# Sixteen-head attention: the value product of a step issued before that step's first tiles instead of after them

## What was changed

`values(m - 1)` is issued at place k = 0 of step m, behind the scores of that place and ahead of its tiles. The tiles of k = 0 come behind it and are followed at once by those of k = 1. Nothing else differs: the same matmuls with the same operands and the same waits, and the programs of the other engines stay as they are. Where k = 0 has no tile, the order is what it was. Within the part of the phase that has tiles, k = 0 has one in the steps m = 1, 2, 4, 5, 6, 7, 9, 11, 13 and 15 (two at m = 2 and m = 5).

```diff
--- before.py
+++ after.py
@@ -950,7 +950,7 @@
                                             ins = nc.tensor.matmul(PS[:, a, :], qs[1 - par][rows, slot, t * P:(t + 1) * P], ks[1 - par][rows, slot, :],
                                                                    start=True, stop=True)
                                         ins.then_inc(s_s1, 1)
-                                    if "cur" in has and k == 1 and m:
+                                    if "cur" in has and k == 0 and m:
                                         values(m - 1)
                                     for name in tiles_of(m, k, has):
                                         tile(name)
```

## What the kernel has to compute

```python
Q, K, V = (_lora_linear(x, W, b, A, B).reshape(N, S, 16, 16) for each of q, k, v)   # N = 32, S = 512
energy = jnp.einsum('nqhd,nkhd->nhqk', Q, K) / jnp.sqrt(16.)
attn = jax.nn.softmax(energy, axis=-1)
out = jnp.einsum('nhqk,nkhd->nqhd', attn, V).reshape(N, S, 256)
x = _layernorm(x + _lora_linear(out, Wo, bo, Ao, Bo))
# second layer: layernorm, local attention in windows of 64 (8 heads), routing of 128 and 256
# positions to a full attention, sum, layernorm
```

## The kernel as it stood

| | |
|---|---|
| three runs | 4763.51 to 4774.12 us, median 4773.85 |
| profiled execution | 4765.55 us, span 4763.8 us |
| PE busy | 4317.6 us (91%), 27192 matmuls |
| VectorE (DVE) busy | 3185.0 us (67%) |
| ScalarE (ACT) busy | 2464.9 us (52%) |
| GpSimd (POOL) busy | 1297.2 us (27%) |
| value product, line 804 | 4096 matmuls |
| stretch 200 to 3300 us | PE busy 2978.92 of 3100 us, granted clock 1.00 |

### Its profile

One profiled execution on the slowest core, in us unless ns is written; L12 is line 12 of the kernel. 1 busy time (PEld: TensorE's weight loads), 2 busy tenths in 40 slices (PEclk: granted clock), 3 DMA queues, 4 the chain that ended last, 5 costly groups with the idle time before them and its releaser, 6 DMA issues. The chain is left out here.

```text
span 4763.8 us, 76928 instructions
## 1 busy us (share of the span) xinstructions
PE 4317.6 (91%) x27192; PEld 2655.4 (56%) x27192; DVE 3185.0 (67%) x6303; ACT 2464.9 (52%) x5279; POOL 1297.2 (27%) x1367
## 2 busy tenths in 40 slices
PE   3799999999999999999999999999998439999998
PEld 1255555555555555555555555555555328888887
DVE  3567766676677766666776667777763566666666
ACT  0355555555555555555555555555555514444443
POOL 1022222222222222222222222222221113443433
PEclk8899999999999999999999999999999669999998
DMA  3222222122221222222222222222100011222221
GB/s 107 81 63 72 72 72 63 63 63 69 70 70 63 63 63 68 74 63 63 70 70 77 63 63 63 70 70 70 59 22 23 6 58 47 78 71 71 78 63 63
DMA packets 192662, 307.38 MB, mean 65 GB/s; under 512 B 40416, under 2 KB 80288, under 8 KB 192288
## 3 DMA queue, kind: packets, MB, share of 16 engines
q1 hardware_dynamic: 192288, 302.48, 20.2%
HBM read 182.52 MB, written 117.70 MB: 63 GB/s over the span
## 5 line engine op out<-in xcount | busy, mean ns | idle before, releaser
L693 DVE TENSOR_REDUCE nmax<-PS 128x2 f32<-128x1024 f32 x1024 | 1252.6, 1223 | 563.2 <-PE PS L950 563.0
L584 ACT ACTIVATE probs<-PS 128x1024 f32<-128x1024 f32 x1024 | 1048.1, 1024 | 663.8 <-PE PS L937 663.2
L531 POOL TENSOR_TENSOR pl_own<-pl_own,recl 128x768 f32<-128x768 f32 x192 | 281.6, 1467 | 1103.7 <-DVE recl L757 1103.7
L804 PE MATMUL PS<-probs,vx 128*17 128x512 f32 x4096 | 541.3, 600 | 0.0
L937 PE MATMUL PS<-qs,ks 50*128 50x512 f32 x2048 | 514.7, 498 | 15.9 <-ACT probs L584 13.0
L950 PE MATMUL PS<-ks,qs 48*128 48x512 f32 x2048 | 442.8, 428 | 65.7 <-DVE nmax L693 47.7
L563 ACT ACTIVATE pl_own<-PS,nml 128x256 f32<-128x256 f32 (+1 forms) x768 | 336.6, 449 | 116.7 <-DVE nml L702 59.8
L937 PEld LDWEIGHTS PS<-qs,ks 50*128 50x128 f32 x2048 | 193.0, 183 | 323.0 <-issue 233.1
L1249 ACT ACTIVATE ph<-PS,nmh 128x257 f32<-128x257 f32 x256 | 118.3, 475 | 314.0 <-DVE nmh L1280 314.0
L950 PEld LDWEIGHTS PS<-ks,qs 48*128 48x128 f32 x2048 | 197.8, 189 | 140.7 <-DVE nmax L693 100.1
L901 PEld LDWEIGHTS PS<-ident,pl_own 128*128 128x128 f32 x1344 | 141.7, 142 | 233.9 <-ACT xn L563 94.6
(11 more groups left out here) (232 smaller groups left out, 8924.8 us busy)
## 6 DMA issues: line engine op xcount, KB each, us to landing
parts_d<-parts SPq DMA_DIRECT2D x256, 256.0 KB, 2.0
qs<-parts_d SPq DMA_DIRECT2D x768, 64.0 KB, 2.2
ks<-parts_d SPq DMA_DIRECT2D x768, 64.0 KB, 2.2
xT_s<-in_xT_dram SPq DMA_DIRECT2D x32, 512.0 KB, 3.8
xn<-in_x_dram SPq DMA_DIRECT2D x32, 512.0 KB, 4.0
norm_d<-xn SPq DMA_DIRECT2D x32, 512.0 KB, 2.6
light_d<-x SPq DMA_DIRECT2D x32, 512.0 KB, 3.5
norm<-norm_d SPq DMA_DIRECT2D x32, 512.0 KB, 5.0
```

What stands on the lines that cost most here:

```text
L531: nc.gpsimd.tensor_tensor(wide, wide, recl[:, h, 0:3].rearrange("p (j a) -> p j a", a=1) .broadcast_to([P, 3, 2 * P]), ALU.mult).then_inc( ...
L584: nc.scalar.activation(probs[:, 2 * (n % 3):2 * (n % 3) + 2, :], PS[:, 2:4, :], ACT.Exp).then_inc(s_p, 1)
L693: nc.vector.reduce_max(top[:, u // 2 % 4, u % 2, :], PS[:, 0:2, :], AX.X, negate=True).then_inc(s_max, 1)
L804: ins = nc.tensor.matmul(PS[32 * r:32 * r + W1, PV_BANK, :], vx[par][:, t, 4 * hg + r, :], probs[:, 2 * ((32 * curs + 2 * m + r // 2) % 3) ...
```

## Measured

The edit hardly moved the run time (-0.36%).

The kernel takes 4752.22 us (median of six runs, 4750.52 to 4768.87) where the kernel before takes 4773.68 us on the same chip: 21.5 us less, ratio 0.9964 with a 95% interval of 0.9952 to 0.9976. It is faster, by about half of what was forecast, and lies inside the range that was given for it; the forecast of 4733 us is 19 us too low. The profiled execution is the slowest of the six, 4768.87 us with a span of 4767.1 us and a mean granted clock of 0.959, so the two profiles are compared phase by phase and not by their spans.

What follows compares the result with a forecast made beforehand. TensorE was taken to set the time, busy 2978.92 of 3100 us. Savings of 1.6 us in each of 31 phases, 50 us, less losses in waits, left about 41 us: 4733 us predicted, range 4710 to 4768 us.

Steps and rivals of the forecast that it cites:

- TensorE's stream closes up: On TensorE, removing switches between kinds of work saves time at several steps; no matmul and no wait is removed.
- a wait of 0.17 us for GpSimd: At m = 15, the value product also fills TensorE's wait for GpSimd's normalisation, 0.17 us a phase.
- The forecast's sum: Per phase: 0.66 us at m = 5, 6, 7, 0.8 us at m = 1, 2, 9, 15, 0.17 us wait; together 1.6 us.
- The estimated 0.2 us at m = 9: At m = 1, 2, 9 and 15, a similar saving of 0.2 us each was estimated, 0.8 us together.
- a gain of 0.22 us: At m = 5, 6 and 7, local projection tiles issued back to back save 0.22 us per pair, 0.66 us a phase.
- the test of the delay: At m = 2, the output projection's 0.98 us delay fits VectorE's 1.13 us between layer norm scaling and eviction of v.
- To count nothing for m = 4: At m = 4, 11 and 13 the second tile or what follows waits for another engine anyhow, so no gain.
- some tenth or fifth: Share of the 50 us saving over 31 phases expected to be lost in waits, leaving about 41 us.
- the 50 us of the sum: Whole kernel: 1.6 us saved in each of 31 phases, before the loss in waits.

## Afterwards

### Why the prediction was half right

- The main cause of the measured gain is what was forecast: TensorE's stream closes up where the value product no longer stands between two tiles of other work. The first stage runs in phases of 16 steps m; in the phases that can be compared (28, those before the pipeline drains) a pair of local projection tiles and the value product take 0.20 and 0.23 us less (m = 6 and 7), the place at m = 2 0.19 us, the one at m = 1 0.15 us, and m = 15, where the value product also fills a wait of 0.17 us for GpSimd, 0.35 us. That is 1.12 us a phase in five steps. A phase in which TensorE's clock stayed at full went from 112.02 to 111.05 us, 27 us over 28 phases; the kernel went from 4773.68 to 4752.22 us, 21.5 us.

- The forecast's sum had 1.6 us a phase, and 0.6 us of it were not there. The estimated 0.2 us at m = 9 came out as 0.00: the second transposes end earlier, and the next scores then wait 0.17 us for ScalarE's exponential. At m = 4 and m = 5, where nothing and a gain of 0.22 us were counted, the three intervals between scores together grew by 0.16 us. The small rest lies in m = 1. (The 0.22 us itself was taken as 3.18 less 2.95 us, which is 0.23 us; nothing hangs on it.)

- The step that failed is the test of the delay. The forecast held the later output projection of m = 2 for harmless, since a delay of 0.98 us "just fits" in the 1.13 us that VectorE had free behind the layer norm's scaling. It looked at the scaling against VectorE's next work, and that did fit, with 0.56 us left. It left out who else stands behind the delayed work. GpSimd computes the layer norm's scale factors and splits the next sequence's Q and K after them in the same program, so the splitting came later by over 1 us against the scores, and onto VectorE's dot products (line 783): 1.53 us for one instead of 0.41 us, mean 0.893 instead of 0.606 us. The maximum behind them came late, and the scores of step 4 waited 0.78 us instead of 0.18 us. With the value product of m = 2 put back alone, the mean is 0.608 us, the wait is 0.2 us again, the three intervals of m = 4 and m = 5 are 0.23 us shorter than before instead of 0.16 us longer, and the kernel takes 4738.48 us against 4775.34 us. With the value product moved at m = 2 alone it takes 4787.69 us, slower than before. With GpSimd's splitting cut to an eighth of its columns the dot products take 0.43 us and the wait is gone.

- The Trainium skill ("SBUF — State Buffer", section "SBUF: two separate sides") says that VectorE and GpSimd share one pair of ports as an exclusive lock, for which a VectorE instruction with two SBUF inputs contends with a GpSimd instruction that reads SBUF. The trace agrees: line 500 (GpSimd's subtraction in the splitting) began at 2034.80 us and took 1.28 us, and the dot product that began at 2034.83 us took 1.53 us, about the rest of line 500 and most of its own 0.41 us. The maxima of line 693, which read PSUM, took 1.19 to 1.23 us throughout.

- To count nothing for m = 4 held only as long as m = 2 was not moved: with m = 2 put back, the move at m = 4 cost nothing. With m = 2 moved it costs 0.18 us a phase in the intervals of m = 4 and m = 5. The move there puts the tile of v later by the length of the value product, and its eviction stands ahead of line 763 (the low half of the normalised rows), for which the first local projection waits. With m = 4 put back alone an undisturbed phase takes 110.90 us instead of 111.05, and the kernel 4735.88 us against 4775.34 us. With GpSimd's splitting cut, the intervals of m = 4 are 0.42 us longer with the whole change than without it, and the wait for line 763 sums to 19.7 us instead of 4.6 us; by the order of the rows this is the later tile of v, which no run isolates.

- The forecast left TensorE's clock out, and the clock changed. In some phases a stretch at 1.2 GHz begins at the end of the longer wait of the scores, which makes the phase longer by 1 to 2.4 us: in the two profiles after, 12 and 10 of 28 phases, in the one before 2, with m = 2 put back 2, with the cut splitting none. The mean granted clock of the usual executions is 0.963 after and 0.966 with m = 2 put back. As an estimate, 0.003 x 2 x 4750 us are 28 us more at half clock, worth up to 14 us; the two kernels differ by 14 us, and their undisturbed phases by only 0.14 x 28 = 4 us. Most of what undoing m = 2 gives back is therefore likely clock, but this share is worked out, not isolated by a run, and the two kernels ran on different chips.

- The expected loss of "some tenth or fifth" in waits was the term that was mis-sized: of the 50 us of the sum 21.5 were measured, so more than half was lost.

### What to carry to other kernels

Moving an independent piece of TensorE work from between two tiles to directly behind the scores saved 0.15 to 0.23 us at each of four places here and nothing at three others, but every tile behind it comes later, so the order is to be chosen step by step: here the change without m = 2, or without m = 4, gains 37 or 39 us where the whole of it gains 21 us. When work is delayed, follow it through all engines that it feeds, to what stands behind it in each one's program, and not only to the one that it delays first. A dense TensorE stream can pay twice for a new wait of under 1 us: here the clock fell behind it in 12 and 10 of 28 phases.

### What was not expected of the hardware

- Two VectorE operations on two SBUF inputs took far longer beside GpSimd's splitting: a dot product (line 783) 0.41 us alone and 1.53 us beside line 500, 3.7 times as long; the subtraction of line 763 0.68 us alone and up to 1.62 us in the kernel before, where it ran beside the splitting. Cutting GpSimd's splitting to an eighth made the kernel before 1.6 us a phase faster (112.02 to 110.42 us), more than the change did.
- The clock fell to 1.2 GHz behind waits of 0.8 us in a stream that is busy for 2873.05 of 3000 us, and in only some of the phases that show the same wait: 12 of 28 after, 7 of 28 with m = 4 put back, and 3 of 28 with m = 2 moved alone. Before the change every phase had a wait of about 1.16 us for line 763, and the clock fell behind it in 2 of 28. What decides between them is open.
